# Router logits by token tile, probability rows by a transpose, and a lead of two dense steps in a hybrid block

**Profile.** The page is one execution under the profiler, slowest core; times in us unless marked ns, Lnnn a source line. Parts: engine busy times, 40 slices in busy tenths (PEclk is TensorE's granted clock), DMA queues, the critical chain, the costliest instruction groups (busy, mean ns, idle before and its releaser), DMA issues.

```text
span 782.8 us, 13863 instructions
## 1 busy us (share of the span) xinstructions
PE 675.1 (86%) x5348; PEld 369.2 (47%) x5348; DVE 577.4 (74%) x1095; ACT 419.0 (54%) x781; POOL 199.4 (25%) x241
## 2 busy tenths in 40 slices
PE   5398999999999999999968889937889799887991
PEld 3143333333333333333324666724357697365781
DVE  3689999999999999899416953338676889794332
ACT  1135988888888888888963211215655432411210
POOL 4334300000000000000100451542134577045252
PEclk9699999999999999999997999977999999999896
DMA  4220232222233357620000113020000000012204
GB/s 124 48 34 2 40 68 51 49 52 52 52 55 56 55 78 81 72 30 10 3 1 0 39 53 88 29 75 2 0 0 2 0 2 1 1 42 60 77 33 126
DMA packets 43001, 32.13 MB, mean 41 GB/s; under 512 B 10476, under 2 KB 38168, under 8 KB 42936
## 3 DMA queue, kind: packets, MB, share of 16 engines
q1 hardware_dynamic: 38360, 25.53, 18.3%
q0 software_dynamic: 2368, 4.41, 1.6%
q10 hardware_dynamic: 2208, 1.31, 0.6%
HBM read 12.74 MB, written 9.86 MB: 29 GB/s over the span
## 4 chain that ended last, share of the span: by engine, by line
PE 52%; DVE 18%; issue 8%; POOL 7%; DMA 6%; ACT 6%; SPq 2%; ACTq 0%; POOLq 0%; DVEq 0%
PE obank L1538 15%; PE ebank L1522 8%; PE mbank L1499 7%; POOL y_dram L702 5%; DVE before L925 4%; PE tbank L1522 4%; DVE xbc L1054 3%; DVE before L923 2%; ACT probs L1263 2%; PE mbank L1683 2%; DVE negmax L822 1%; DMA ks<-halves 1%; ACT o_sb L1271 1%; PE mbank L1550 1%; PE mbank L1778 1%
## 5 line engine op out<-in xcount | busy, mean ns | idle before, releaser
L822 DVE TENSOR_REDUCE negmax<-mbank 128x2 f32<-128x1024 f32 x256 | 311.4, 1225 | 23.3 <-PE mbank L1499 21.5
L1263 ACT ACTIVATE probs<-ebank 128x512 f32<-128x512 f32 x325 | 185.6, 597 | 42.8 <-PE ebank L1522 18.7
L1538 PE MATMUL obank<-probs,values 128*32 128x256 f32 x2048 | 163.4, 391 | 7.1 <-ACT o_sb L1271 5.3
L1522 PE MATMUL ebank<-qs,ks 64*128 64x512 f32 x325 | 123.4, 497 | 1.4 <-DMA qs<-maxrows 1.2
L1499 PE MATMUL mbank<-ks,qs 62*128 62x512 f32 x512 | 107.9, 406 | 15.4 <-DMA ks<-halves 13.5
L1263 ACT ACTIVATE probs<-tbank 128x512 f32<-128x512 f32 x170 | 101.5, 597 | 12.1 <-PE ebank L1522 4.9
L1538 PEld LDWEIGHTS obank<-probs,values 128*32 128x32 f32 x2048 | 40.8, 108 | 96.3 <-issue 57.5
L1522 PE MATMUL tbank<-qs,ks 64*128 64x512 f32 x170 | 84.4, 497 | 0.0
L1522 PEld LDWEIGHTS ebank<-qs,ks 64*128 64x128 f32 x325 | 45.6, 183 | 62.4 <-ACT probs L1263 52.4
L1499 PEld LDWEIGHTS mbank<-ks,qs 62*128 62x128 f32 x512 | 50.4, 187 | 28.1 <-issue 15.9
L666 POOL TENSOR_TENSOR x<-x,att 128x128 f32<-128x128 f32 x16 | 7.3, 458 | 213.6 <-DVE att L844 213.6
(11 more groups left out here) (259 smaller groups left out, 998.0 us busy)
## 6 DMA issues: line engine op xcount, KB each, us to landing
w<-in_L_ffn_W_dram SPq DMA_DIRECT2D x16, 256.0 KB, 4.5
qs<-halves SPq DMA_DIRECT2D x62, 64.0 KB
ks<-halves SPq DMA_DIRECT2D x62, 64.0 KB
sorted_dram<-zeros SPq DMA_DIRECT2D x2, 1120.0 KB, 13.2
y_dram<-y_sb SPq DMA_DIRECT2D x8, 256.0 KB, 2.4
gathered<-y_dram SPq DMA_DIRECT2D x8, 256.0 KB, 3.9
sorted_x<-sorted_dram SPq DMA_DIRECT2D x14, 129.0 KB, 2.4
x<-in_L_attn_a_x_dram SPq DMA_DIRECT2D x2, 512.0 KB, 5.7
```

Of the source, the lines that this page charges most:

```text
L822: dve.tensor_reduce(negmax[:, p % 2, :, h, i], mbank[:, max_item(m) % 2, :].rearrange("p (u n) -> p u n", u=2), AX.X, ALU.max, negate=True ...
L1263: act.activation(probs[:, s % PROB_RING, e % 2, e % 4 // 2 * HALF:(e % 4 // 2 + 1) * HALF], bank_of(item), ACT.Exp, scale=ATT_SCALE).then_ ...
L1522: pe.matmul(bank_of(item), ks[k, slot, i * P:(i + 1) * P], qs[k, slot, h * HALF:(h + 1) * HALF], start=True, stop=True).then_inc(s_efill, 1)
L1538: ins = pe.matmul(bank[6][q:q + VCOLS, first:first + HALF // 2], values_flat[:, v:v + VCOLS], probs[:, s % PROB_RING, u, h * HALF + first: ...
```

**Timings so far.**

- time, median of 3 runs: 782.07 us (781.39 to 783.65)
- profiled execution, its own time: 785.01 us
- profiled execution, span: 782.8 us
- TensorE matmul busy: 675.1 us, 86%
- VectorE busy: 577.4 us, 74%
- ScalarE busy: 419.0 us, 54%
- GpSimd busy: 199.4 us, 25%

**Computes.**

```python
def _route(tokens, router_w):
    T = tokens.shape[0]                       # 2048
    E = router_w.shape[0]                     # 8
    capacity = int(math.ceil(T / E * CAPACITY_FACTOR))     # 320
    logits = tokens @ router_w.T
    probs = jax.nn.softmax(logits, axis=-1)
    top1_idx = jnp.argmax(probs, axis=-1)
    top1_prob = jnp.max(probs, axis=-1)
    order = jnp.lexsort((-top1_prob, top1_idx))
    ...
    keep = jnp.zeros((T,), bool).at[order].set(keep_sorted)
    return jnp.where(keep, top1_idx, 0).astype(jnp.int32)

for e in range(E):
    h = jax.nn.relu(tokens @ W1[e] + b1[e])
    y = h @ W2[e] + b2[e]
    out = out + jnp.where((final_e == e)[:, None], y, 0.0)
```

**Patch.** The router's logits are now made tile by tile with the tokens on the partitions: `xnT` is the stationary operand and the eight router columns move, so no copy and no transposes back are needed. The products of one group of four tiles stand in TensorE's order behind the transposes of the next group. The top probabilities ([128, 16]) are transposed once to [16, 128], copied by VectorE (`probT`), and 16 products with one column of the identity, broadcast, spread one row each over all partitions. `EARLY`, the number of dense steps ahead of these products, goes from 3 to 2; `OUT_STEPS` stays at (29, 53). Semaphores follow the new order.

```diff
--- before.py
+++ after.py
@@ -28,7 +28,7 @@
 ROW = D + 1
 FILL = 112
 QUAD = 32
-EARLY = 3
+EARLY = 2
 OUT_STEPS = (29, 53)
 STEPS = 4 * TILES
 RANK_RING = 6
@@ -175,7 +175,7 @@
 
 
         scope.close()
-        diag = sb("diag", [P, TILES, P])
+        probT = sb("probT", [TILES, P])
         prow = sb("prow", [P, TOK])
         before = sb("before", [P, RANK_RING, HALF], BF16)
         hidden = sb("hidden", [P, 2, FT, HALF])
@@ -258,12 +258,12 @@
         s_zl = sem("s_zl")
         s_el = sem("s_el")
         s_oh = sem("s_oh")
-        s_dg = sem("s_dg")
         s_pw = sem("s_pw")
         s_pwc = sem("s_pwc")
         s_bf = sem("s_bf")
-        s_lt = sem("s_lt")
-        s_lc = sem("s_lc")
+        s_pr = sem("s_pr")
+        s_pt = sem("s_pt")
+        s_pc = sem("s_pc")
         s_rk = sem("s_rk")
         s_slot = sem("s_slot")
         s_scat = sem("s_scat")
@@ -872,11 +872,9 @@
                 wide = [P, TILES, EXPERTS]
 
                 dve.wait_ge(s_rt, f + 1)
-                logits = bank[4].rearrange("p (c q e) -> p q c e", c=4, q=4)[:, :, :, 0:EXPERTS]
-                link(dve.tensor_reduce(top.rearrange("p (q c) -> p q c", q=4), logits, AX.X, ALU.max))
-                link_to(dve.tensor_tensor(z_log[:].rearrange("p (q c) e -> p q c e", q=4), logits,
-                                          top.rearrange("p (q c) -> p q c", q=4).unsqueeze(3).to_broadcast([P, 4, 4, EXPERTS]),
-                                          ALU.subtract), s_zl, f + 1)
+                logits = bank[4][:, 0:TILES * EXPERTS].rearrange("p (t e) -> p t e", t=TILES)
+                link(dve.tensor_reduce(top, logits, AX.X, ALU.max))
+                link_to(dve.tensor_tensor(z_log[:], logits, top.unsqueeze(2).to_broadcast(wide), ALU.subtract), s_zl, f + 1)
 
                 if f == 0:
                     dve.wait_ge(s_moew, 16 * 6)
@@ -885,13 +883,12 @@
                 dve.wait_ge(s_el, f + 1)
                 dve.tensor_reduce(left_of, w_log[:], AX.X, ALU.max)
                 link(dve.tensor_reduce(total_e, e_log[:], AX.X, ALU.add))
-                link(dve.reciprocal(prob, total_e))
-                for c in range(4):
-                    dve.tensor_tensor(diag[:, 4 * c:4 * c + 4, :], ident[:].unsqueeze(1).to_broadcast([P, 4, P]),
-                                      prob[:, 4 * c:4 * c + 4].unsqueeze(2).to_broadcast([P, 4, P]), ALU.mult).then_inc(s_dg, 1)
+                dve.reciprocal(prob, total_e).then_inc(s_pr, 1)
                 dve.tensor_tensor(onehot[:], leftb, left_of.unsqueeze(2).to_broadcast(wide), ALU.is_equal).then_inc(s_oh, 1)
 
                 dve.tensor_scalar(elsewhere, left_of, float(EXPERTS), None, ALU.is_lt)
+                dve.wait_ge(s_pt, f + 1)
+                dve.tensor_copy(probT[:], bank[4][0:TILES, P:2 * P]).then_inc(s_pc, 1)
                 link(dve.scalar_tensor_tensor(base, left_of, -float(CAP), own_row[:], ALU.mult, ALU.subtract))
                 link(dve.tensor_scalar(base, base, float(SLOTS), None, ALU.add))
                 if f == 0:
@@ -1293,9 +1290,6 @@
                     act.activation(routerT[:, 0:EXPERTS], bank[5][:, 0:EXPERTS], ACT.Copy)
                     act.activation(b1T[:], bank[5][:, P:P + EXPERTS * FT], ACT.Copy).then_inc(s_wtc, 1)
                 transposed(k)
-                act.wait_ge(s_lt, f + 1)
-                act.activation(prow[:, 0:HALF], bank[4], ACT.Copy).then_inc(s_lc, 1)
-
                 act.wait_ge(s_zl, f + 1)
                 act.activation(e_log[:], z_log[:], ACT.Exp).then_inc(s_el, 1)
                 for i in range(16):
@@ -1435,16 +1429,6 @@
             pe.matmul(bank[5][:, 0:P], wqkv[:, 1, :], rot[:], start=True, stop=True).then_inc(s_wt, 1)
 
             def transpose_tiles(k, src, groups_of_tiles=range(4)):
-                if k == 3:
-                    pe.wait_ge(m_gm, TILES)
-
-                    for n, i in enumerate((0, 2, 1, 3)):
-                        past(pe, s_trc, 4 * k + n - 1)
-                        for c in range(4):
-                            pe.wait_ge(m_tile, 2 * (4 * (n // 2) + c) + n % 2 + 1)
-                            ins = pe.transpose(tr_bank(k, n)[:, c * P:(c + 1) * P], src[:, 4 * i + c, 0:D], ident[:])
-                        ins.then_inc(s_tr, 1)
-                    return
                 for i in groups_of_tiles:
                     if k == 2:
                         pe.wait_ge(m_un[max(i - 1, 0)], 1)
@@ -1454,6 +1438,21 @@
                     for c in range(4):
                         ins = pe.transpose(tr_bank(k, i)[:, c * P:(c + 1) * P], src[:, 4 * i + c, 0:D], ident[:])
                     ins.then_inc(s_tr, 1)
+
+            def transpose_group(k, n):
+
+                if k != 3:
+                    transpose_tiles(k, xn, [n])
+                    return
+
+                i = (0, 2, 1, 3)[n]
+                if n == 0:
+                    pe.wait_ge(m_gm, TILES)
+                past(pe, s_trc, 4 * k + n - 1)
+                for c in range(4):
+                    pe.wait_ge(m_tile, 2 * (4 * (n // 2) + c) + n % 2 + 1)
+                    ins = pe.transpose(tr_bank(k, n)[:, c * P:(c + 1) * P], xn[:, 4 * i + c, 0:D], ident[:])
+                ins.then_inc(s_tr, 1)
 
             pe.wait_ge(s_wtc, 2)
 
@@ -1592,18 +1591,26 @@
                     pe.wait_ge(s_moew, 16 * 6)
                     pe.transpose(bank[5][:, 0:EXPERTS], router[:], ident[0:EXPERTS, 0:EXPERTS])
                     pe.transpose(bank[5][:, P:P + EXPERTS * FT], b1rows[:], ident[0:EXPERTS * FT, 0:EXPERTS * FT]).then_inc(s_wt, 1)
-                transpose_tiles(k, xn)
-
-                pe.wait_ge(s_wtc, 3)
-                for n, q in enumerate((0, 2, 1, 3) if k == 3 else range(4)):
+
+                order = (0, 2, 1, 3) if k == 3 else (0, 1, 2, 3)
+
+                def logits(n):
+
+                    if n == 0:
+                        pe.wait_ge(s_wtc, 3)
+                        past(pe, m_u, TILES * f)
                     pe.wait_ge(s_trc, 4 * k + n + 1)
-                    ins = pe.matmul(bank[4][q * QUAD:(q + 1) * QUAD, :], routerT[:], xnT[:, q * HALF:(q + 1) * HALF],
-                                    start=True, stop=True)
-                ins.then_inc(s_lt, 1)
-                pe.wait_ge(s_lc, f + 1)
-                for c in range(4):
-                    ins = pe.transpose(bank[4][:, c * P:(c + 1) * P], prow[:, c * P:(c + 1) * P], ident[:])
-                ins.then_inc(s_rt, 1)
+                    for i in range(4 * order[n], 4 * order[n] + 4):
+                        ins = pe.matmul(bank[4][:, i * EXPERTS:(i + 1) * EXPERTS], xnT[:, i * P:(i + 1) * P],
+                                        routerT[:, 0:EXPERTS], start=True, stop=True)
+                    if n == 3:
+                        ins.then_inc(s_rt, 1)
+
+                for n in range(4):
+                    transpose_group(k, n)
+                    if n > 0:
+                        logits(n - 1)
+                logits(3)
                 pe.wait_ge(s_ew, 32 * EXPERTS)
 
 
@@ -1635,10 +1642,15 @@
                 for step, i in dense[:EARLY]:
                     step(i)
 
+                pe.wait_ge(s_pr, f + 1)
+                pe.transpose(bank[4][0:TILES, P:2 * P], r8[:, 2, :], ident[:]).then_inc(s_pt, 1)
+                pe.wait_ge(s_pc, f + 1)
                 for c in range(4):
-                    pe.wait_ge(s_dg, 4 * f + c + 1)
-                    pe.matmul(bank[c], ones[:], diag[:, 4 * c:4 * c + 4, :].rearrange("p t n -> p (t n)"),
-                              start=True, stop=True).then_inc(s_pw, 1)
+                    for i in range(4):
+                        tile = 4 * c + i
+                        ins = pe.matmul(bank[c][:, i * P:(i + 1) * P], ident[0:TILES, tile:tile + 1].to_broadcast([TILES, P]),
+                                        probT[:], start=True, stop=True)
+                    ins.then_inc(s_pw, 1)
                 pe.wait_ge(s_oh, f + 1)
                 for n in range(STEPS):
 
```

**Outcome.** The kernel now needs 1.8% more time.

The changed kernel takes 796.68 us (median of 4 runs, 791.45 to 798.27) against 782.76 us for the kernel before in the same comparison: a ratio of 1.0176, 95% interval 1.0148 to 1.0204. It is 13.9 us slower. The profiled execution took 798.27 us, its span is 796.1 us.

The account below looks back on a forecast made before the run. VectorE was taken to set the pace in fronts and rank loops (busy 34.4 of 36 us). 782.1 - 2.3 (fronts) + 5.1 (eviction stalls) = 784.9, rounded down for slack to 784.6 us; range 780.0 to 787.3.

Parts of the forecast that it names:

- The evictions: Rank loops of both expert stages: VectorE's evictions wait for TensorE's output product, 1.2 and 1.35 us each, four stalls, 5.1 us lost.
- The probability rows: Front, second stage: transpose, copy and four small products (about 1.1 us) replace 2.5 us of diagonal products, 0.6 us won.
- the front's gain: Fronts of both expert stages: 1.7 us stay won in the second, perhaps 0.6 in the first, 2.3 us together.
- The logits: Front, second stage: a group of four eight-column products costs 0.5 to 1.0 us, logits ready about 1.9 us sooner.
- The dense step pushed behind the loop: Behind the rank loop: this dense step should hide behind the scatter; no cost was given.
- The sum: Whole kernel: 782.1 less 2.3 for the fronts plus 5.1 for the stalls, 784.9, rounded down to 784.6 us.
- 0.3 taken off for slack: Rank loop: the sum of 784.9 us was rounded down to 784.6 us for slack in the loop.

**Why the prediction named the right side and missed the size.**

The change made the kernel 13.9 us slower (782.76 to 796.68 us). Two causes of nearly equal size account for it. The lead of two dense steps costs 6.7 us (alone in the kernel before: 783.29 to 789.97 us; put back to three in the changed kernel: 796.68 to 789.76), because VectorE's evictions then wait for TensorE. The 16 small products of the probability rows cost 7.8 us (put back to the old rows in the changed kernel: 788.84 us), and 7.3 of these come from their using only 16 rows: with the same products over 128 rows the kernel took 789.38 us, as TensorE's granted clock stayed at 1.00 where it was at 0.50 with 16. With both causes put back and only the logits by tile left, no difference can be told from the kernel before (781.19 us against 783.29, ratio 0.9960 to 1.0011).

- **The evictions: right in mechanism, a little low in size, and without their aftermath.** The prediction said that with a lead of two the dense product that VectorE's evictions after steps 29 and 53 need comes behind the ranks of those very steps, and that the four waits would add 5.1 us. They are 1.35 to 1.53 us each, 5.4 us more than before. With the evictions moved to steps 32 and 56 the waits fall to 0.16 to 0.34 us and the time to 790.13 us, the same as with the lead of three: the distance between the two is what counts, not the lead itself. What the prediction lacked is the clock. TensorE runs out of work in each wait too (1.18 to 1.21 us idle before the next rank), and 2.8 to 5.4 us after the start of each of the four waits its granted clock fell to 0.50, for 3 to 7 us; a dense step of the hidden layer then takes 2.05 us instead of 1.10, and the end of the loop 8.6 and 7.6 us instead of 6.4. The Trainium skill, "TensorE: Matmul & The Clock Gate", section "What's actually happening", says that the clock is set by how busy the engine has been recently; the trace agrees here: in the runs without these waits the clock stayed at 1.00 from the first slots to the last. But the waits do not settle it alone: over the four kernels that have them it fell behind 12 of 16.

- **The probability rows: wrong.** The prediction let a transpose, its copy and 16 products on TensorE replace 2.5 us of diagonal products on VectorE, with the 16 taking "over 4 us", 0.6 us won at the first row and some of the front's gain lost again as the ranks start late. They took 4.75 us in the first stage and 7.19 us in the second, and cost most behind themselves. In the first stage the clock stood at 1.00 when they began and fell to 0.50 within them, although TensorE had no gap in them and only 0.37 us ahead of them; in the second it was at 0.50 when they began and did not rise until 4 us behind them. So the loops ran most of their first 8 us at the lower clock, and the way from the first comparison to the first slots took 11.4 and 12.6 us instead of 9.0. With the same 16 products contracted over 128 rows (zeros behind the 16, a gap of 0.44 us ahead), the clock stayed at 1.00, the way was 9.0 us in both stages and the time 789.38 us. The failed step is the assumption that small products cost their own duration only; the prediction had nothing for their effect on the clock, which is 7.3 us. If "busy" is read as the engine's busy time, the section of the Trainium skill named above and the measurement differ here: TensorE was busy for 5.00 of 5.00 us, within and directly behind the 16-row products, and its clock was at 0.50. The measurement decides.

- **The logits: wrong in size.** The prediction had a group of four eight-column products at 0.5 to 1.0 us and the logits 1.9 us sooner in the second stage. A group took 1.03 us at the full clock (0.26 a product) and 1.71 at the lower one, which the fronts mostly run at. Four products of 128 columns take 1.14 us at the full clock: cutting the columns from 128 to 8 saved a tenth. Each product still loads 128 columns of weights (weight loads busy 0.97 us of the 1.03). With the logits alone the reductions of the second stage started 4.3 us after the last normalisation instead of 4.4, where the prediction had 1.9 us less.

- **The dense step pushed behind the loop: right.** From the last slots to the first expert tile's transpose the second stage took 10.1 us after and 11.1 us before.

- **The sum.** Predicted +2.5 us: 5.1 lost at the evictions, 2.3 won in the fronts, 0.3 taken off for slack; measured +13.9. The fronts won nothing (together they took 3.7 us more in the profiled execution), the effect of the 16-row products on the clock (7.3 us) was missing, and so was the clock behind the waits. The side came out right through the eviction waits; the larger cause was not foreseen at all.

What stays open: how much of the lead's 6.7 us is waiting and how much is clock was read from the traces only, and varies between executions. With the old rows, and with products over 128 rows, a loop with both waits and no fall of the clock took 2.6 and 2.8 us longer than before, one with a fall behind both waits 4.9 and 3.9. Why the clock falls behind a wait in one stage and not in the other is not shown; with the lead of two alone it also fell once in each stage ahead of the first wait. A kernel with the lead of three and the new rows over 128 rows was not tried.

**What to carry to other kernels.**

When a step in TensorE's order moves against another engine's order, look for every place where that engine waits for it: here the two steps after which VectorE evicts, a constant that was not edited, were as much part of the change as the lines that were. Price small TensorE products by their weight loads, not by their columns, and look at the granted clock of the work behind them: the products' own time was the smaller part of their cost. If a short contraction must be used on the way into dense work, filling the unused rows with zeros cost nothing that showed here (789.38 us against 788.84 with the old rows) and kept the clock.

**What the hardware showed that was not expected.**

TensorE's clock fell from 1.00 to 0.50 within 16 products of 16 rows that followed each other without a gap (4.75 us), and did not within the same products over 128 rows (3.84 us). The number of rows made no difference to the products' own time at the full clock; the copies that wait for each four of them start 0.89 us apart in the changed kernel (423.00 and 423.89) and 0.90 and 0.89 us apart with 128 rows:

```profile
425.98 0.60 ACT L1301 ACTIVATE prow<-mbank 128x512 f32<-128x512 f32 x1 [1.12 <-PE mbank L1652]
426.88 0.60 ACT L1301 ACTIVATE prow<-mbank 128x512 f32<-128x512 f32 x1 [0.30 <-PE mbank L1652]
427.77 0.60 ACT L1301 ACTIVATE prow<-mbank 128x512 f32<-128x512 f32 x1 [0.30 <-PE mbank L1652]
```

That a product of few rows takes as long as one of 128 is also what the Trainium skill says ("TensorE: Matmul & The Clock Gate", section "Why this matters for your kernels", on products with a contraction below 128).
